# A graph network front end: the node pass and the index pass of a GAT kernel joined into one block

## The edit

The two passes become one block without a barrier between them. A loop of 58 steps runs the search at its own rate; from step 6 on, every third step also takes a node tile, so that 18 of the 52 tiles lie within the search and 34 behind it. Behind the search VectorE runs the index steps as a generator, two groups of them (PACE) ahead of each remaining tile's statistics, while TensorE and ScalarE go on with the tiles. The norm of a row moves from VectorE (subtract, multiply) to ScalarE (Identity with scale and bias; VectorE makes the bias once for four tiles). The comparison and the sum of the searched edges, two instructions of VectorE, become one ScalarE Sign with its accumulated sum, and the histogram turns sums of signs into counts. The node rows are kept in a ring of six groups of four tiles in place of all 52. The edge pieces are loaded by one queue in place of two, the scatter of tile n waits for that tile's scores, and PSUM banks and two large buffers are shared. The arithmetic of the index steps is the same.

```diff
+XG = 6
+HEAD = 6
+RATE = 3
+DURING = (NB + 6 - HEAD + RATE - 1) // RATE
+PACE = 2
+SUMS = 1
...
 # SyncE
-            for i in range(GB):
-                n = i * XB
-                sp.dma_start(x[:, n:n + XB, :], a["x"][n * BK:(n + XB) * BK, :].rearrange("(n p) d -> p n d", p=BK)
-                             ).then_inc(x_in[i], 16)
+            def load(i):
+                wait(sp, xn_ready, (i - XG + 1) * XB)
+                sp.dma_start(x[:, i % XG, :, :], a["x"][i * XB * BK:(i + 1) * XB * BK, :].rearrange("(n p) d -> p n d", p=BK)
+                             ).then_inc(x_in[i], 16)
...
+            for i in range(XG, GB):
+                load(i)
+            sp.wait_ge(pad_out, 16 * 6)
+            sp.wait_ge(par_ready, 1)
+            for q in range(Q):
+                for i in range(2):
+                    at0 = sp.value_load(par[0:1, i, q:q + 1], min_val=0, max_val=(Q + 1) * CAP)
+                    for j, edges in enumerate((k.dst_pad, k.src_pad)):
+                        sp.dma_start(took[:, 2 * j + i, q, :], edges[bass.ds(at0, CAP)].rearrange("(p j) -> p j", p=P)
+                                     ).then_inc(taken, 16)
...
 # VectorE
-            def norm(n):
-                wait(dve, t_ready, n - 1)
-                V.tensor_scalar(xn[:, n % 2, :], x[:, n, :], mv[:, n, 0:1], rstd[:, n:n + 1], ALU.subtract, ALU.mult
-                                ).then_inc(xn_ready, 1)
-            def inside(n):
-                dve.wait_ge(found_in[n % 4], n // 4 * 16 + 16)
-                wait(dve, within_ready, n)
-                c(V.tensor_tensor(under[:, :], found[:, n % 4, :], own[:, n:n + 1].to_broadcast([BK, SW]), ALU.is_le))
-                c.done()
-                V.tensor_reduce(within[:, n:n + 1], under[:, :], AX.X, ALU.add).then_inc(within_ready, 1)
...
+            def counting(n):
+                if 2 <= n < NB + 2:
+                    chosen(n - 2)
+                if n < NB:
+                    reached(n)
...
+            for n in range(HEAD):
+                counting(n)
+                if n in (1, 2):
+                    dve.wait_ge(x_in[n - 1], 16)
+                    for m in range(XB):
+                        statistics((n - 1) * XB + m)
+                    deviations(n - 1)
+                if n in (3, 4):
+                    score_weights(n - 3)
+                if n == HEAD - 1:
+                    inverses(0)
+                    inverses(1)
+            for n in range(HEAD, NB + 6):
+                counting(n)
+                if n % RATE == HEAD % RATE:
+                    feature((n - HEAD) // RATE)
+            histogram()
+            steps = places()
+            for t in range(DURING, NB):
+                for i in range(PACE):
+                    next(steps, None)
+                feature(t)
+            for i in steps:
+                pass
...
 # ScalarE
+            def norm(n):
+                wait(act, bias_ready, n // XB + 1)
+                wait(act, t_ready, n - 1)
+                nc.scalar.activation(xn[:, n % 2, :], x[:, n // XB % XG, n % XB, :], ACT.Identity, bias=nbias[:, n:n + 1],
+                                     scale=rstd[:, n:n + 1]).then_inc(xn_ready, 1)
+            def inside(n):
+                act.wait_ge(found_in[n % 4], n // 4 * 16 + 16)
+                wait(act, within_ready, n - 1)
+                nc.scalar.activation(under[:, n % 2, :], found[:, n % 4, :], ACT.Sign, bias=own_v[:, n:n + 1], scale=-1.0,
+                                     accum_out=within[:, n:n + 1]).then_inc(within_ready, 1)
...
+            for n in range(NB + 6):
+                if n >= 6:
+                    inside(n - 6)
+                if n == HEAD - 1:
+                    norm(0)
+                    norm(1)
+                    turned(0)
+                if n >= HEAD and n % RATE == HEAD % RATE:
+                    rows((n - HEAD) // RATE)
+            for n in range(DURING, NB):
+                rows(n)
...
 # TensorE
+            for n in range(NB + 6):
+                if n < NB:
+                    count(n)
+                if n == HEAD - 1:
+                    pe.wait_ge(wlr_ready, 1)
+                    pe.wait_ge(loaded, 4 * 16)
+                    transposes(0)
+                if n >= HEAD and n % RATE == HEAD % RATE:
+                    tile((n - HEAD) // RATE)
...
+            for n in range(DURING, DURING + SUMS):
+                tile(n)
             pe.wait_ge(sum_asked, 1)
...
+            for n in range(DURING + SUMS, NB):
+                tile(n)
             pe.wait_ge(turn_asked, 1)
...
-            node_pass(nc, a, k)
-            index_pass(nc, a, k)
+            front_pass(nc, a, k)
```

More of the change, by code:

```diff
@@ L130, in block, with scatter_starts, front_pass @@
         return self.stack.enter_context(self.nc.Block())
-def node_pass(nc, a, k):
+def scatter_starts(nc, k, pool, starts, width, ready, done):
+    for n in range(NB):
+        pool.wait_ge(ready, n + 1)
+        nc.gpsimd.indirect_dma_start(
+            out=starts, out_offset=bass.IndirectOffsetOnAxis(ap=k.index[:, 0, n:n + 1], axis=0),
+            in_=k.er[:, n, 0:width], in_offset=None, bounds_check=P * T - 1, oob_is_err=False).then_inc(done, 16)
+def front_pass(nc, a, k):
     with Scope(nc, "na") as s:
@@ L143, in node_pass @@
         thr = s.sb("thr", [P, SL, NB])
-        own = s.sb("own", [BK, NB])
-        ones = s.sb("ones", [P, 1], BF16)
+        own_v = s.sb("own_v", [BK, NB])
+        ones_h = s.sb("ones_h", [P, 1], BF16)
         mask = s.sb("mask", [P, 2, SL, BK + 1], BF16)
-        piece = s.sb("piece", [BK, NB], I32)
+        piece_i = s.sb("piece_i", [BK, NB], I32)
         found = s.sb("found", [BK, 4, SW], I32)
-        under = s.sb("under", [BK, SW], BF16)
+        under = s.sb("under", [BK, 2, SW], BF16)
         within = s.sb("within", [BK, NB])
-        cum = s.sb("cum", [BK, NB])
+        cum_v = s.sb("cum_v", [BK, NB])
         cum1 = s.sb("cum1", [BK, NB])
         iop1 = s.sb("iop1", [BK, 1])
-        shift = s.sb("shift", [BK, BK])
+        half = s.sb("half", [BK, 1])
+        nbias = s.sb("nbias", [BK, NB])
+        shift_v = s.sb("shift_v", [BK, BK])
         corner = s.sb("corner", [BK, BK])
-        x = s.sb("x", [BK, NB, D])
+        x = s.sb("x", [BK, XG, XB, D])
         blank = s.sb("blank", [P, T // BL * 8])
@@ L168, in node_pass @@
         loaded, first_in, pad_out = s.sem("loaded"), s.sem("first_in"), s.sem("pad_out")
-        iota_made, step = s.sem("iota_made"), s.sem("step")
+        iota_made, step_v = s.sem("iota_made"), s.sem("step_v")
         const_ready, wlr_ready = s.sem("const_ready"), s.sem("wlr_ready")
@@ L179, in node_pass @@
         blanked, blank_out = s.sem("blanked"), s.sem("blank_out")
[L180 to L185, removed]
-            for i in range(GB):
-                n = i * XB
-                sp.dma_start(x[:, n:n + XB, :], a["x"][n * BK:(n + XB) * BK, :].rearrange("(n p) d -> p n d", p=BK)
-                             ).then_inc(x_in[i], 16)
[L190 to L229, removed]
-            c.done()
[L231 to L255, removed]
-            def norm(n):
-                wait(dve, t_ready, n - 1)
-                V.tensor_scalar(xn[:, n % 2, :], x[:, n, :], mv[:, n, 0:1], rstd[:, n:n + 1], ALU.subtract, ALU.mult
-                                ).then_inc(xn_ready, 1)
[L262 to L269, removed]
-            def inside(n):
-                dve.wait_ge(found_in[n % 4], n // 4 * 16 + 16)
-                wait(dve, within_ready, n)
-                c(V.tensor_tensor(under[:, :], found[:, n % 4, :], own[:, n:n + 1].to_broadcast([BK, SW]), ALU.is_le))
-                c.done()
-                V.tensor_reduce(within[:, n:n + 1], under[:, :], AX.X, ALU.add).then_inc(within_ready, 1)
[L278 to L303, removed]
-                    c(V.bn_stats(stats[:, n + 2 * XB, :], x[:, n + 2 * XB, :]))
-                    if m == XB - 1:
-                        deviations(i + 2)
-                if m == XB - 2 and 1 <= i < GB - 1:
-                    inverses(i + 1)
-                if n >= 1:
-                    chosen(n - 1)
-                if n >= 4:
-                    inside(n - 4)
-            chosen(NB - 1)
-            for n in range(NB - 4, NB):
-                inside(n)
-            dve.wait_ge(within_ready, NB)
-            dve.wait_ge(piece_ready, NB)
-            c(V.tensor_copy(cum[:, :], piece[:, :]))
-            c(V.memset(cum1[:, 0:1], 0.0))
-            c.done()
-            c(V.scalar_tensor_tensor(cum[:, :], cum[:, :], float(SW), within[:, :], ALU.mult, ALU.add))
-            c.done()
-            V.tensor_copy(cum1[:, 1:NB], cum[:, 0:NB - 1]).then_inc(cum_ready, 1)
-            dve.wait_ge(hist_ready, 1)
-            c(V.tensor_copy(k.hist[:, :], p_h[0:NB, 0:BK]))
-            c.done()
-            c(V.tensor_tensor(k.hist[:, :], k.hist[:, :], p_h[0:NB, P:P + BK], ALU.subtract))
-            c.done()
@@ L330, in _ @@
-        @block.scalar
-        def _(act):
```

(180 more changed lines are left out.)

733 lines of the change are left out of this document (421 added, 312 removed).

## The program it belongs to

```python
def gat_conv(x, W, attn_l, attn_r, src, dst, n_nodes):
    H, D = attn_l.shape
    feat = (x @ W).reshape(n_nodes, H, D)
    el = jnp.einsum('nhd,hd->nh', feat, attn_l)
    er = jnp.einsum('nhd,hd->nh', feat, attn_r)
    e = jax.nn.leaky_relu(el[src] + er[dst], NEG_SLOPE)
    m = jax.ops.segment_max(e, dst, num_segments=n_nodes)
    ex = jnp.exp(e - m[dst])
    denom = jax.ops.segment_sum(ex, dst, num_segments=n_nodes)
    alpha = ex / denom[dst]
    out = jax.ops.segment_sum(alpha[:, :, None] * feat[src], dst, num_segments=n_nodes)
    return out.reshape(n_nodes, H * D)
...
xn = _layernorm(x, axis=-1)
x = x + _L0_gnn_ref(xn, ...) + _L0_mix_ref(xn[None], ...)[0]
x = x + _L0_ffn_ref(_layernorm(x, axis=-1)[None], ...)[0]
```

## Where the time went without the edit

| | |
|---|---|
| time, median of 3 runs | 3173.92 us (3173.16 to 3178.45) |
| the profiled execution | 3176.11 us, span 3173.9 us |
| busy share: PE / DVE / ACT / POOL | 65% / 71% / 60% / 66% |
| TensorE clock granted over the span | 0.775 |
| first four slices of 79.3 us, PE busy in tenths | 6 9 0 0 |
| first four slices, DVE | 6 8 8 3 |
| first four slices, POOL | 2 4 1 7 |
| first four slices, clock granted in tenths | 9 9 5 5 |

### One profiled run, no edit

One profiled execution on the slowest core, in us unless ns is written; L12 is line 12 of the kernel. 1 busy time (PEld: TensorE's weight loads), 2 busy tenths in 40 slices (PEclk: granted clock), 3 DMA queues, 4 the chain that ended last, 5 costly groups with the idle time before them and its releaser, 6 DMA issues. The chain is left out here.

```text
span 3173.9 us, 33647 instructions
## 1 busy us (share of the span) xinstructions
PE 2075.0 (65%) x7292; PEld 1314.6 (41%) x7292; DVE 2254.1 (71%) x5492; ACT 1904.7 (60%) x6229; POOL 2088.2 (66%) x1989
## 2 busy tenths in 40 slices
PE   6900355555555444454448500799999999999999
PEld 5700233333333333333326400455555556555565
DVE  6883699999998888888866444666666666766522
ACT  2400588888887777677747432556666666666532
POOL 2417777777777777777627677777777777777300
PEclk9955576666675555555559855899999999999999
DMA  7510899999999999999955467666666666666400
GB/s 232 157 24 9 306 369 378 376 376 372 373 363 371 368 358 368 372 364 356 347 183 136 92 202 249 215 208 210 207 212 214 211 212 212 205 225 203 149 21 13
DMA packets 242083, 779.02 MB, mean 245 GB/s; under 512 B 69020, under 2 KB 116977, under 8 KB 215225
## 3 DMA queue, kind: packets, MB, share of 16 engines
q0 software_dynamic: 124960, 364.74, 35.9%
q1 hardware_dynamic: 86843, 391.15, 32.4%
q10 hardware_dynamic: 30078, 20.99, 2.7%
HBM read 399.48 MB, written 378.12 MB: 245 GB/s over the span
## 5 line engine op out<-in xcount | busy, mean ns | idle before, releaser
L1468 POOL DMA_INDIRECT e_rows<-scratch_table,k_src x1664 | 1738.1, 1045 | 555.4 <-issue 337.9
L1601 ACT ACTIVATE e_rows<-e_rows 128x64 f32<-128x64 f32 (+1 forms) x4160 | 1190.3, 371 | 3.4
L1578 DVE SCALAR_TENSOR_TENSOR e_ring<-e_ring,k_same,e_rows 128x520 f32<-128x520 f32 (+1 forms) x1560 | 967.0, 620 | 243.8 <-ACT e_rows L1601 159.4
L2173 PE MATMUL e_p_y<-e_wfo,e_h 128*121 128x256 f32 x1664 | 385.7, 386 | 30.6 <-DVE e_y L1959 29.7
L2173 PEld LDWEIGHTS e_p_y<-e_wfo,e_h 128*121 128x121 f32 x1664 | 308.7, 187 | 125.8 <-issue 65.9
L2147 PE MATMUL e_p_a<-e_xt,e_wf 128*128 128x484 f32 x832 | 358.6, 574 | 0.7 <-ACT e_xt L2101 0.7
L2159 PE MATMUL e_p_b<-e_h,e_wf 128*128 128x484 f32 x832 | 357.2, 572 | 0.0
L2086 ACT ACTIVATE e_h<-e_p_a,e_shift,e_scale 128x484 f32<-128x484 f32 x208 | 154.7, 751 | 224.9 <-PE e_p_a L2147 224.9
L1004 PE MATMUL e_p_kv<-e_wkv,nd_feat 128*121 128x512 f32 x208 | 185.2, 1043 | 115.2 <-DVE nd_feat L909 114.8
L1959 DVE SCALAR_TENSOR_TENSOR e_y<-e_p_y,e_w,e_y 121x256 f32<-121x256 f32 x416 | 180.8, 476 | 101.0 <-PE e_p_y L2173 100.8
L1547 DVE TENSOR_TENSOR e_rows<-e_rows,e_shared 128x4096 f32<-128x4096 f32 x52 | 229.7, 4416 | 18.5 <-ACT e_rows L1594 18.2
(11 more groups left out here) (416 smaller groups left out, 3414.0 us busy)
## 6 DMA issues: line engine op xcount, KB each, us to landing
scratch_rows_a<-e_ring SPq DMA_DIRECT2D x104, 2112.0 KB
scratch_rows_b<-e_ring SPq DMA_DIRECT2D x104, 1032.0 KB
e_rows<-scratch_table,k_src POOLq DMA_INDIRECT x1664
scratch_table<-na_frow ACTq DMA_DIRECT2D x52, 245.8 KB
scratch_table<-hi_frow ACTq DMA_DIRECT2D x52, 124.8 KB
na_x<-in_x SPq DMA_DIRECT2D x13, 484.0 KB
e_wkv<-in_x SPq DMA_DIRECT2D x52, 121.0 KB
scratch_res<-e_wkv SPq DMA_DIRECT2D x52, 121.0 KB
```

Source lines behind the costliest of these rows:

```text
L1468: nc.gpsimd.indirect_dma_start(out=rows[:, n % B, g, :], out_offset=None, in_=table, in_offset=bass.IndirectOffsetOnAxis(ap=k.src[:, n * G ...
L1578: nc.vector.scalar_tensor_tensor(ring[:, i, j - c0, 0:W + H], prev, k.same[:, n * G + j:n * G + j + 1], rows[:, rb, j, 0:W + H], ALU.mult, ...
L1601: last = nc.scalar.activation(rows[:, rb, j, at], rows[:, rb, j, at], ACT.Copy, scale=rows[:, rb, j, W + h:W + h + 1])
L2173: last = nc.tensor.matmul(self.p_y[bank][0:BK, i * D:(i + 1) * D], self.h2[:, e % 2, kt, v:v + BK], self.wfo[:, e, kt, :], start=kt == 0, ...
```

## Forecast, written ahead of the run

Ahead of the edge pass TensorE, VectorE and GpSimd bound successive stages; overlapping 34 tiles with index steps starts the scatter near 194 instead of 225 us, scatters unchanged at 76 us: 3174 - 31 = 3143 us, range 3122 to 3168 us.

## Timing with the edit

New time over old: 0.9969, so close to no change.

The changed kernel takes 3164.5 us (3163.73 to 3166.36, 7 runs) beside 3173.92 us: ratio 0.9969, 95% interval 0.9958 to 0.9981, a gain of 9.4 us where 31 us were forecast. The profiled execution took 3165.26 us, its span is 3163.4 us.

A forecast was written before the change was run, and what follows sets the result against it.

The forecast's parts named there:

- What bounds the front of the program: Ahead of the edge pass: node pass bound by TensorE, first index steps by VectorE, then scatters on GpSimd; the edge pass waits.
- an unchanged 76 us of scatters: Ahead of the edge pass: 52 scatters on GpSimd take 60.7 + 15.5 = 76 us, left as they are by the change.
- The missing barrier: Ahead of the edge pass: named as gone in the step to a 31 us earlier start, without a size of its own.
- The stage behind the search: 34 tiles beside the index steps: about 2.8 us a tile, 95 us in all, scatter starting near 194 us.
- tied by the square roots: Behind the search: square roots tie VectorE (66 + some 18 us) and TensorE (75 us) within three tiles; neither hides fully.
- the pace of the search: Search: 1.45 us a step, from GpSimd 1.06 + 0.3, VectorE about 1.0, TensorE 2.2 + 0.5 us for three; ends near 90 us.
- The start of the search: Search: the pace of 1.45 us a step was to hold from about 5 us on.
- The strongest way to the other side: Behind the search: TensorE's clock at 0.50, about 4.3 us a tile, scatter near 243 us, 3190 us; slower by over 0.2%: 0.07.

## Looking back

### Why the prediction had the right direction and three times the gain

**The main cause of the measured gain is the overlap of 34 node tiles with the index steps; what kept it at 9.4 us is the ring of four buffers for gathered edges.** With a tile at every search step, and so no overlap with the index steps, the new block was slower than the kernel before (ratio 1.0021, first scatter at 233.8 us instead of 224.4 us). With the overlap the first scatter comes at 211.5 us, 22.3 us earlier than without, 12.9 us earlier than before. With eight buffers instead of four and nothing else changed it comes at 193.6 us, and the kernel takes 0.9911 (0.9894 to 0.9927) of the time before: 3149.69 us beside 3178.62 us, 29 us less.

Point by point:

- *What bounds the front of the program.* The prediction put the edge pass's start down to the first scatter plus an unchanged 76 us of scatters. The first row gather of the edge pass came 12.4 us earlier (311.98 to 299.63 us) with the scatter 12.9 us earlier; the program's span fell by 10.5 us. That held, though the last scatter started at 299.6 us before, so that they do not end near 304 us as was written.
- *The missing barrier.* It stood ahead of the index steps. VectorE idled 2.5 us there before (162.3 to 164.8 us) and 0.1 us at the same place without it. With a tile at every step, where the barrier is gone and nothing overlaps, the way from the histogram's products to the scatter took 61.1 us instead of 64.2 us. So some 3 us at most were due to it, and the prediction's sum gave it no term of its own.
- *The stage behind the search.* The prediction's 2.8 us a tile make 95 us for 34 tiles; its own start of the scatter, 194 us, leaves 97 us (the two sums differ by 2 us). The histogram's products ran at 115.4 us, and the scatter started 96 us later. The size held. Of its reason, TensorE and VectorE tied by the square roots, the trace has the waits: ScalarE waited up to 8.9 us for a bias behind VectorE's index steps, and at the end VectorE waited 14.0 us for TensorE's last tiles. But VectorE was busy only 70.2 us of the 96 us, where 84 us were counted, and TensorE 79.2 us at a clock of 0.91, where 75 us were; so part of the match is luck. Whether another order of the two would shorten it was not tried.
- *The step that failed: the pace of the search.* The prediction added up each engine's work for one step (GpSimd's 1.06 + 0.3 us was the largest), rounded it up to 1.45 us without a stated reason, let it run from about 5 us on, and so had the search end near 90 us. The last gather started at 111.0 us and its Sign at 114.0 us. Between the fourth gather, at 23.9 us, and the last a gather took 1.81 us; with eight buffers it took 1.45 us, with no tiles and four buffers 1.44 us. So the work bears the forecast pace, and what was put at nothing without a reason is the wait for a free buffer. At 1.45 us a step four buffers cover 5.8 us (an estimate, 4 x 1.45) from the start of a gather to the end of its Sign. The median landing was 3.7 us, but seven gathers reached their Sign only 5.6 to 6.7 us after their start, all of them beside a load of 484 KB of node rows, and a gather that lands in time can wait for ScalarE to finish a node tile. GpSimd waited 21.7 us for the Sign, ScalarE 22.2 us for gathers, and TensorE 13.3 us for the norm behind them.
- *The start of the search.* It didn't run at the forecast pace from 5 us on either: four gathers had started by 23.9 us, because VectorE takes the first statistics and score weights between the first counts and waits for their data in line (3.9 us for the second load of node rows alone). With eight buffers the last Sign ended at 97.4 us, 7 us behind the forecast end of the search, and yet the histogram's products ran at 98.3 us where 97 us were forecast: 7 us had been set aside between the two, and it took 1 us. So the scatter at 193.6 us with eight buffers, beside the forecast 194 us, owes something to luck.
- *The strongest way to the other side, the clock.* It was named for the wrong stage: behind the search, where 0.50 was feared, it was 0.91 (and its 3190 us are 3192 us by its own terms). In the search it was 0.78, and products that take 1.95 us at 1.00 took 3.73 us in stretches at 0.50. The Trainium skill, "TensorE: Matmul & The Clock Gate", section "HAM oscillation — how this bites in real kernels", describes work that is cut by waits for data and falls back to half rate each time. The trace agrees: 0.78 with four buffers, 0.93 with eight, same matmuls. The clock does not set the pace by itself. Between 24 and 90 us it was 0.77 in the changed kernel, 0.76 with the comparison of edges on VectorE and 0.87 with the Sign one step earlier, at 1.81, 1.80 and 1.78 us a gather; with five buffers it was 0.84, at 1.66 us. How much of the 18.4 us by which the last gather comes earlier with eight buffers is the clock's was not measured.
- *Moving work to ScalarE.* The prediction gave it no price. With a tile at every step one tile's turn on ScalarE is 2.40 us, more than the 2.19 us by which TensorE bound the node pass before. With one tile for three steps ScalarE was busy 59% of the search. With the comparison and sum of edges back on VectorE the time didn't change measurably (0.9954, 0.9938 to 0.9971, beside 0.9969, 0.9958 to 0.9981), nor did the pace (1.80 us). So which of the two engines reads the gathers is not the matter.

Two rivals fell. That the gather's round trip with nothing beside it sets the pace with four buffers: without tiles it ran at 1.44 us on four. That the tiles' load on TensorE and ScalarE sets it: with eight buffers they are all there, and it is 1.45 us. It takes both, the tiles beside the search and a shallow ring. What of the tiles matters more, the turns in which the reader is away or the landings that come late beside their loads, was not separated: leaving the tiles out takes away both. The Sign one step earlier gave 1.78 us and only moved the wait from GpSimd (21.7 to 17.3 us) to ScalarE (22.2 to 26.0 us), which speaks for the landings. Five buffers gave 1.66 us and 0.9934, between four and eight. The Trainium skill, "DMA: Bandwidth & Descriptors", section "Anatomy of one DMA — SWDGE (gpsimd) path", puts a DMA's fixed cost at about 2.0 us and most of it into the receipt of the write rather than the setup. The runs agree that a gather's latency is longer than the engine's time for it: 2.8 us from issue to landing with no tile beside it, 3.7 us with tiles, for 1.02 us of GpSimd. The measured 2.8 to 3.7 us decide here.

### What to carry to other kernels

When stages are joined, a pace worked out from busy times holds only if the buffers between in-order engines cover the longest absence of the reader plus the latest landing of the transfer: count that turn from the time line, not from averages, and look at what else is being loaded when it is long. When two engines each wait for the other in the list of waits (here 21.7 and 22.2 us), try the depth of the ring between them before moving work; here the number of buffers took the gain from 0.3% to 0.9%. Undo the overlap alone to see what the rest of a change costs: here it was a loss of 0.2%.

### What the runs showed of the hardware

- The landing of the same gather (121 rows of 208 words) took 2.8 us in the median with the search alone, 3.7 us with one tile for three steps and four buffers, 4.0 us with five and 5.0 us with eight: each landed later, and the whole was faster. The number in flight is not all of it: with four buffers the kernel before had 4.0 us and the kernel with a tile at every step 4.3 us.
- Seven gathers that started within 1.2 us of a load of 484 KB by another queue reached their reader 5.6 to 6.7 us after their start in the changed kernel, and four 6.1 to 7.8 us with eight buffers. Whether the load is the cause was not tested.
- The indirect DMA instruction itself took 1.02 us of GpSimd in the median in the changed kernel and 1.38 us with a tile at every step, for the same gather; why was not looked into.
- ScalarE's Sign with an accumulated sum is two records, 0.47 us and 0.19 us for the readout; the VectorE pair it replaced took 0.37 and 0.37 us.
